# Low-rank expert factors: one full-precision product of 64 rows against two rounded passes of 128 rows

**Profile.** How to read it: one execution, slowest core, us unless ns; L and a number is a source line. 1 busy time by engine, 2 the same in 40 slices (tenths; PEclk the granted TensorE clock), 3 DMA queues, 4 the chain that set the end, 5 groups by cost and what they waited for, 6 DMA issues and landing times.

```text
span 806.3 us, 14755 instructions
## 1 busy us (share of the span) xinstructions
PE 795.3 (99%) x5116; PEld 710.1 (88%) x5116; DVE 507.5 (63%) x1074; ACT 462.2 (57%) x1255; POOL 395.0 (49%) x543
## 2 busy tenths in 40 slices
PE   9899999999999999999999999999999999999997
PEld 8688898999999999999999999899888888888887
DVE  5677676476476566557557658667785454454575
ACT  5777686677577677667767776643343232332322
POOL 3777587486576667567567656120011010110493
PEclk9999999999999999999999999999999999999999
DMA  9200010000000000000000000203010110100002
GB/s 333 103 28 2 1 61 1 1 8 2 0 8 2 1 7 2 2 2 6 1 1 8 1 2 2 79 1 94 38 40 2 40 40 1 40 0 1 1 1 105
DMA packets 8170, 21.53 MB, mean 27 GB/s; under 512 B 1561, under 2 KB 4249, under 8 KB 7969
## 3 DMA queue, kind: packets, MB, share of 16 engines
q1 hardware_dynamic: 7520, 20.51, 7.5%
q10 hardware_dynamic: 576, 0.08, 0.1%
HBM read 18.48 MB, written 2.11 MB: 26 GB/s over the span
## 4 chain that ended last, share of the span: by engine, by line
PE 93%; DVE 2%; POOL 1%; ACT 1%; issue 1%; DMA 1%; ACTq 0%; DVEq 0%; POOLq 0%
PE ps_o L663 14%; PE ps_proj L540 9%; PE ps_proj L542 9%; PE ps_proj L541 9%; PE ps_s L540 7%; PE ps_s L541 7%; PE ps_s L542 7%; PE ps_turn L592 4%; PE ps_y L540 4%; PE ps_y L541 4%; PE ps_y L542 4%; PE ps_turn L610 3%; PE ps_turn L540 2%; PE ps_turn L541 2%; PE ps_turn L542 2%; PE ps_o L542 2%
## 5 line engine op out<-in xcount | busy, mean ns | idle before, releaser
L663 PE MATMUL ps_o<-vaug,probs 128*128 128x129 f32 x1024 | 135.3, 275 | 1.6 <-POOL probs L1654 0.9
L663 PEld LDWEIGHTS ps_o<-vaug,probs 128*128 128x128 f32 x1024 | 129.1, 191 | 8.0 <-POOL probs L1654 1.4
L984 ACT ACTIVATE ps_s<-ps_s,knorm 128x512 f32<-128x512 f32 x128 | 79.1, 657 | 95.7 <-PE ps_s L542 95.5
L1267 DVE RECIPROCAL rden<-ps_o 128x2 f32<-128x2 f32 x128 | 21.8, 170 | 154.0 <-PE ps_o L663 153.9
L1660 POOL TENSOR_TENSOR we_lo<-raw_e,we_hi 128x512 fp32r<-128x512 f32 x22 | 28.4, 1316 | 182.3 <-ACT we_hi L1027 182.3
L1237 DVE TENSOR_TENSOR prod<-ps_proj,cs 128x1024 f32<-128x1024 f32 x76 | 92.5, 1217 | 10.9 <-ACT sq L927 10.9
L1605 POOL TENSOR_TENSOR root<-ssq,powers 128x4 f32<-128x4 f32 x76 | 77.7, 1023 | 27.6 <-ACT sq L927 27.6
L927 ACT ACTIVATE sq<-ps_proj 128x128 f32<-128x128 f32 x304 | 79.9, 278 | 18.2 <-PE ps_proj L542 15.2
L1621 POOL TENSOR_TENSOR prod<-prod 128x512 f32<-128x512 f32 x62 | 80.0, 1290 | 9.9 <-DVE prod L1237 9.9
L540 PE MATMUL ps_proj<-w_hi,h_hi 128*128 128x512 f32 x192 | 83.1, 433 | 0.9 <-DVE w_lo L1180 0.5
L1652 POOL TENSOR_SCALAR_AFFINE_SELECT probs<-probs 128x256 f32<-128x256 f32 x64 | 26.3, 410 | 106.1 <-ACT probs L992 105.8
(11 more groups left out here) (212 smaller groups left out, 2178.1 us busy)
## 6 DMA issues: line engine op xcount, KB each, us to landing
raw_e<-in_we SPq DMA_DIRECT2D x8, 768.0 KB, 4.3
raw_p<-in_wqkv SPq DMA_DIRECT2D x6, 512.0 KB, 8.1
raw_e<-in_wo SPq DMA_DIRECT2D x4, 512.0 KB, 11.6
x_all<-in_x SPq DMA_DIRECT2D x1, 1536.0 KB, 7.0
out<-acc SPq DMA_DIRECT2D x3, 512.0 KB, 2.6
x_all<-in_wmod SPq DMA_DIRECT2D x1, 1024.0 KB, 10.0
gates_a<-gate_rows_dram SPq DMA_DIRECT2D x8, 128.0 KB, 2.9
gates_b<-gate_rows_dram SPq DMA_DIRECT2D x1, 1024.0 KB, 8.0
```

The costliest lines, as they stand in the source:

```text
L663: mm = pe.matmul(ps_o[:, h * (D + 1):(h + 1) * (D + 1)], probs[:, s % 2, at:at + P], vaug[b % 2][:, k, i // 2, :], start=(h == 0 and k == ...
L984: act.activation(ps_s[:, t, :], ps_s[:, t, :], ACT.Tanh, scale=knorm[:, b % 2, t, i // 2:i // 2 + 1]).then_inc(tanh_done, 1)
```

**Old kernel.**

| what | value |
|---|---|
| median time (3 runs, 808.2 to 809.51) | 808.46 us |
| the profiled execution: own time / span | 808.01 / 806.3 us |
| busy TensorE / VectorE / ScalarE / GpSimd | 99% / 63% / 57% / 49% |
| TensorE's share of the chain of work that ended last | 93% |
| granted TensorE clock | 1.0 |
| busy between 555 and 574 us (19 us): TensorE / VectorE / ScalarE / GpSimd | 19.00 / 14.01 / 7.11 / 1.23 us |
| busy between 600 and 616 us (16 us): the same | 16.00 / 10.44 / 3.68 / 0.00 us |
| ScalarE's rounding of 128x512 to float32r, mean | 629 ns |
| load of 768 KB of expert weights, issue to landing | 4.3 us |
| load of lowA (64 partitions), issued at 555.90 us, landing | 4.6 us |

**Reference program.**

```python
x = L0_attn_hidden_states
mod = (_silu(L0_c) @ L0_wmod).reshape(L0_c.shape[0], 6, 1, -1)      # sa, ca, ga, sb, cb, gb
h = _layernorm(x, axis=-1) * (1 + ca) + sa
x = x + ga * _L0_attn_ref(h, wq, wk, wv, wo, query_scale, key_scale)
h = _layernorm(x, axis=-1) * (1 + cb) + sb
x = x + gb * _L0_ffn_ref(h, ...)

# _L0_ffn_ref, E = 8 experts, F = 256, R = 64, NL = 2
weights = _router_weights(x, Wr, temperature)
gate = jnp.einsum('btd,edf->ebtf', x, Wg)
up = jnp.einsum('btd,edf->ebtf', x, Wu)
gate = gate.at[:NL].add(jnp.einsum('btd,edr,erf->ebtf', x, Ga, Gb))
up = up.at[:NL].add(jnp.einsum('btd,edr,erf->ebtf', x, Ua, Ub))
mid = jax.nn.silu(gate) * up
out = jnp.einsum('ebtf,efd->ebtd', mid, Wd)
out = out.at[:NL].add(jnp.einsum('ebtf,efr,erd->ebtd', mid[:NL], Da, Db))
return jnp.einsum('bte,ebtd->btd', weights, out)
```

**Modification.** The low-rank factors are loaded twice, once into each half of the 128 partitions. ScalarE rounds both; GpSimd then overwrites the lower half of the rounded A with the rest of A, and writes the rest of B into a buffer of its own. A product is then two rounded passes over 128 rows, one with the rounded B and one with the rest of B, in place of one full-precision product over 64 rows.

```diff
-        lowA = place("lowA", [R, NL, 3, E], F32, wo_at)
-        lowB = place("lowB", [R, NL, 3, E], F32, wo_at + 4 * NL * 3 * E)
+        lowA = place("lowA", [P, NL, 3, E], F32, wo_at)
+        lowB = place("lowB", [P, NL, 3, E], F32, wo_at + 4 * NL * 3 * E)
+        lowA_both = place("lowA_both", [P, NL, 3, E], F32R, qT_at + 2 * 4 * 4 * E)
+        lowB_hi = place("lowB_hi", [P, NL, 3, E], F32R, wo_at + 4 * H * E + 4 * B * E)
+        lowB_lo = place("lowB_lo", [P, NL, 3, E], F32R, wo_at + 4 * NL * 3 * E)
...
             sp.wait_ge(y_ready, B)
-            sp.dma_start(lowA[:], a["lowA"]).then_inc(low_in, 16)
-            sp.dma_start(lowB[:], a["lowB"]).then_inc(low_in, 16)
+            for half in (slice(0, R), slice(R, P)):
+                sp.dma_start(lowA[half], a["lowA"]).then_inc(low_in, 16)
+                sp.dma_start(lowB[half], a["lowB"]).then_inc(low_in, 16)
...
                 if i == 0:
-                    pe.wait_ge(low_in, 32)
                     pe.wait_ge(x_updated, B)
                 elif i == 1:
                     bank_free(len(TURN_LIST), 0)
                 else:
                     pe.wait_ge(we_added, i - 1)
+                pe.wait_ge(low_split, 2 * e + 2)
                 for k in range(KT):
-                    mm = pe.matmul((ps_y[:], ps_turn[:, 0, :])[i % 2][:, k * F:(k + 1) * F], lowA[:, e, m3, k * P:(k + 1) * P],
-                                   lowB[:, e, m3, :], start=(k == 0), stop=True, skip_group_check=True)
+                    dst, at = (ps_y[:], ps_turn[:, 0, :])[i % 2][:, k * F:(k + 1) * F], slice(k * P, (k + 1) * P)
+                    pe.matmul(dst, lowA_both[:, e, m3, at], lowB_hi[:, e, m3, :], start=(k == 0), stop=False, skip_group_check=True)
+                    mm = pe.matmul(dst, lowA_both[:, e, m3, at], lowB_lo[:, e, m3, :], start=False, stop=True, skip_group_check=True)
                 mm.then_inc(low_ready, 1)
...
+            def low_round(e):
+                act.wait_ge(low_in, 64)
+                if e == 0:
+                    act.wait_ge(scores_ready, ALL)
+                    act.wait_ge(y_ready, B)
+                act.activation(lowA_both[:, e], lowA[:, e], ACT.Copy).then_inc(low_rounded, 1)
+                act.activation(lowB_hi[:, e], lowB[:, e], ACT.Copy).then_inc(low_rounded, 1)
...
                 if m == NEXT:
                     modulate2(B - 1)
+                    low_round(0)
+                if m == NEXT + 1:
+                    low_round(1)
...
             inv_std2(B - 1)
+            for e in range(NL):
+
+                pool.wait_ge(low_rounded, 2 * e + 2)
+                pool.tensor_tensor(lowA_both[R:P, e], lowA[R:P, e], lowA_both[R:P, e], ALU.subtract).then_inc(low_split, 1)
+                pool.wait_ge(low_split, 2 * e + 1)
+                pool.tensor_tensor(lowB_lo[:, e], lowB[:, e], lowB_hi[:, e], ALU.subtract).then_inc(low_split, 1)
+                pool.wait_ge(low_split, 2 * e + 2)
```

More of the change, by code:

```diff
@@ L380, in build @@
         low_in = sem("low_in")
+        low_rounded = sem("low_rounded")
+        low_split = sem("low_split")
         out_done = sem("out_done")
```

**After the run.** About level: a run takes 0.41% less time than it did.

The changed kernel takes 805.26 us (median of 7 runs, 804.49 to 807.44) against 809.01 us for the kernel before (7 runs, 808.2 to 809.64): ratio 0.9959, 95% interval 0.9949 to 0.997, so about 3.3 us less (2.4 to 4.1); the two medians lie 3.75 us apart. The forecast was 805.2 us.

A forecast was written before the change was run, and what follows sets the result against it. The prediction took TensorE as the bound: 2.9 us from six cheaper products plus 0.2 to 0.7 us from format-change gaps gave 3.1 to 3.6 us saved, hence 805.2 us, range 804.4 to 806.8 us.

The forecast's parts named there:

- TensorE is the bound, and the sum of its saved time is the gain: Between 555 and 616 us TensorE is never idle and sets the time; only its own time for six low-rank products counts.
- A product costs 0.96 us before and 0.48 after, 2.9 us for six: On TensorE, two full-precision multiplications per low-rank product become four rounded ones of 0.12 us each, saving 2.9 us over six.
- 0.2 to 0.7 us more from gaps where full-precision and rounded multiplications meet: Around TensorE's four product blocks, format-change gaps of 0.09 us before and an estimated 0.1 us after disappear, saving 0.2 to 0.7 us.
- None of the waits is on the path: Loads, roundings and subtractions finish before TensorE needs the operands at 573.85 us, so the added work costs no time.
- ScalarE ends its two roundings 1.8 us after it is free, its idle time takes that up, and GpSimd needs about 2 us for each of two subtractions and is done 2.3 us early: First expert's preparation: roundings end at 567.5 us, 2.53 us of idle time absorbs a 1.5 us slip, subtractions end near 571.5.
- The loads are there about 8 us after the first is issued, before ScalarE turns to them: The doubled factor loads, 1.57 MB issued from 555.9 us, land by about 564 us, before ScalarE is free at 565.67.

**Why the prediction was right, and which of its steps missed.**

**The main cause.** The gain is TensorE's own time in the four places (blocks) where it makes the six low-rank products. TensorE sets the time there, so what it saves comes off the end. With only these multiplications put back to one full-precision multiplication of 64 rows, and the new loads, roundings and subtractions left in, the kernel took 808.43 us against 808.36 for the one before (ratio 1.0002, interval 0.9993 to 1.0011), where the change itself measured 805.26 against 809.01 (0.9959). Each pair was measured side by side. From the last multiplication ahead of a block to the third behind it, TensorE took 9.09 us over the four blocks before and 5.67 us after, 3.42 us less. The same sums agree with the time of the change and of each of the three variants that were timed in 12 runs:

| products made as | sum of the four stretches | ratio by it | ratio measured |
|---|---|---|---|
| full precision, 64 rows | 9.08 us | 1.0000 | 1.0002 |
| three rounded passes, 64 rows | 8.20 us | 0.9989 | 0.999 |
| two rounded passes, 128 rows, each twice | 7.95 us | 0.9986 | 0.9987 |
| two rounded passes, 128 rows (the change) | 5.67 us | 0.9958 | 0.9959 |

(The third column is 1 less the difference to 9.09 us over 808.4, for the change over 809.0. The intervals of the fourth are about 0.001 either way, so the two rows in the middle are not told apart by their times.)

**The terms of the gain.** Of each stretch, the steps outside the products (the one into the block and two of the next `up` step) take 0.12 + 0.23 + 0.23 = 0.58 us where all multiplications are rounded and over 128 rows. What differs beside that gives three terms, with the runs that separate them:

- The format: a product in full precision over 128 rows takes 0.86 us, in two rounded passes over 128 rows 0.47 us (four steps of 0.118). Six of them: about 2.4 us gained. (The stretches sum to 7.63 us with the former and 5.15 with the latter and the wait removed, which gives 2.5.)
- The row count: going from 128-row multiplications to 64-row ones and back costs about 0.4 us a block, with the formats alike or not. In full precision the stretches sum to 9.08 us with 64 rows and 7.63 with 128 (one run), about 1.5 us gained.
- A new wait: 0.5 us lost, below.

2.4 + 1.5 - 0.5 = 3.4 us. The page "TensorEngine Tiling (Array Packing)" of the Trainium skill says under "Key Properties" that changing the tiling mode drains TensorE. If a plain multiplication of 64 rows between 128-row ones is such a change, it pays on both sides by that rule, and the traces agree, with 0.4 us for the way in and out together; the drain itself shows in no trace. "FP8 and Floating Point Precision" of the Trainium skill says under "TensorE Precision Notes" that true FP32 takes four passes. The trace agrees nearly: 0.86 us against 0.24 for a single rounded pass of the same two multiplications, 3.6 to 1.

**Point by point.**

- *TensorE is the bound, and the sum of its saved time is the gain*: right. With every rounded pass made twice the stretches were 2.28 us longer than with the change, and the ratio was 0.9987 in place of 0.9959.
- *A product costs 0.96 us before and 0.48 after, 2.9 us for six*: the size was off. 0.96 was read off a block that held both the products and the steps in and out of 64-row multiplications. The product alone is 0.86 us, so the format brings 2.4 us.
- *0.2 to 0.7 us more from gaps where full-precision and rounded multiplications meet*: the step that failed. The gaps are no matter of the format. Three rounded passes over 64 rows, with rounded neighbours, have gaps too (0.20, 0.23, 0.21 and 0.34 us where 0.12, 0.12, 0.12 and 0.23 are usual); full precision over 128 rows costs no more than its 0.86 us a product, with the usual steps around it. The gaps go with the row count, and they are worth 1.5 us, part of which had been booked under the product.
- *None of the waits is on the path*: missed once. The second product writes a bank that VectorE must first have emptied of the router logits. Before, that copy ended at 574.59 us and the product began at 574.82, 0.2 us of hidden margin. Counted from the start of the block, the first product now ends 0.5 us sooner while the copy has not moved, and TensorE waits 0.4 us. With VectorE's copy moved ahead of three other operations (one run), the step fell from 0.52 to 0.12 us and the stretch from 2.03 to 1.51 us. But a later step of TensorE then took 0.3 us more, a wait for another bank that VectorE empties, so some 0.2 us was gained over the four blocks.
- *ScalarE ends its two roundings 1.8 us after it is free, its idle time takes that up, and GpSimd needs about 2 us for each of two subtractions and is done 2.3 us early*: right. The roundings ended 1.7 us after ScalarE was free, its idle time ahead of the second gate activation shrank from 2.53 to 1.33 us, the subtractions took 1.85 us each, and the margin was 2.5 us.
- *The loads are there about 8 us after the first is issued, before ScalarE turns to them*: off. Four loads of 384 KB took 9.8 us (557.09 to 566.92), and ScalarE began 0.06 us after the last had landed, about 0.1 us later than it could have. The estimate had taken the 4.3 us of a 768 KB load of expert weights. The factors load more slowly: before the change two loads of 384 KB already took 6.4 us (555.90 to 562.26), and the four now landed about 1.8 us apart, though issued 0.6 us apart. It cost nothing, by the 2.5 us behind it.

The misses nearly cancel: 0.5 us less from the format, about 1 us more from the row count than the gaps had been given, and 0.5 us for the wait. That is why the total, 3.1 to 3.6 us, held the measured one, and it is luck. So is the closeness of 805.2 to 805.26 us: the runs of the changed kernel spread over 3 us, and the kernel before, 808.46 us in the three runs that the forecast started from, came out at 809.01 in seven. What stays open: the row-count term rests on one run with full precision over 128 rows and on the steps in the trace of the three passes, not on a timed pair of its own, and why a change of the row count costs this is not shown.

**What to carry to other kernels.**

On a saturated TensorE count its instructions from start to start, and read the first steps on both sides of a block too: a 64-row multiplication between 128-row ones here cost about 0.4 us on top of its own time, nearly as much as a whole product in the new form (0.47). Stacking the value and the rest of a thin operand over the unused rows therefore saves twice, a pass and the switch. When a step of the bounding engine gets shorter, list what its next step waits for, with the margins of before: a margin of 0.2 us became a wait of 0.4. And when such a wait is removed, look for the next one: here over half of what was won came back as a wait further on, since VectorE's chain had not become shorter.

**What the runs showed of the hardware.**

A rounded pass of 256 columns costs the same over 64 rows as over 128, 0.12 us from start to start inside a block. GpSimd's subtraction of 768 columns took 1.85 us on 64 partitions and on 128.

The spread of the runs goes with the clock. In the profiled run of the changed kernel the granted clock fell to 0.59 and 0.56 in the two windows from 42 to 46 us, close to the lower of the two levels, and all that followed came 1.2 us later. TensorE had idled 2.15 us just before, up to 41.07 us, but the kernel before did the same and its clock stayed at 1.00. The other profiled runs have the same idle stretch of 2.14 or 2.15 us: with the full-precision products over 64 rows put back the clock stayed at 1.00 behind it, and in the four others it fell to 0.50 or 0.51 in one window between 42 and 46 us. The lower the mean clock, the later the loads of the factors are issued: at 555.90 and 556.25 us with 1.0, 557.09 and 557.58 with 0.998, 557.62 with 0.997, 558.48 and 558.51 with 0.996. The seven runs of the changed kernel follow their mean clock roughly: 804.49 and 805.07 us at 1.0, 804.87 at 0.999, 805.75 and 805.9 at 0.998, 805.26 at 0.997, and 807.44 at 0.995. A difference of 1 us between two single profiles of this kernel says nothing until their clocks have been compared.
